# Expert stage: thresholding one head of eight on ScalarE, with GpSimd adding its two parts

## The diff under test

Head 1, the second of the first pair, is no longer thresholded by VectorE. ScalarE writes `relu(score - thr)` in place of the plain copy of this head, then the sign of that into a new array `step1`, and scales `step1` by `thr`. GpSimd adds both parts to head 0: `relu(score - thr) + thr * sign(relu(score - thr))`, which is one addition more for each tile (`ADDS` is 7 instead of 6). ScalarE's copies of the first pair wait for `thr_ready`, and VectorE forms a column `nthr` with the negated threshold. TensorE's wait for the second pair is now for one thresholded head and for ScalarE's four writes. On GpSimd the product with the hidden values moves behind the third addition. Semaphore counts follow.

```diff
--- before.py
+++ after.py
@@ -22,6 +22,8 @@
 EPS = 1e-5
 
 EH, NK, TOPK = 8, 32, 16
+KEPT = EH - 1
+ADDS = 7
 NE = NK * NK
 EB = NE // P
 
@@ -186,7 +188,7 @@
         kept_ready, added_ready, turnA_ps, turn_ps = count("kept_ready added_ready turnA_ps turn_ps")
         high_ready, cut_ready, low_ready, cand_ready = count("high_ready cut_ready low_ready cand_ready")
         reach_ready, slack_ready, best_ready, cut2_ready, last_ready = count("reach_ready slack_ready best_ready cut2_ready last_ready")
-        off_ready, thr_ready = count("off_ready thr_ready")
+        off_ready, thr_ready, sign_ready, step_ready = count("off_ready thr_ready sign_ready step_ready")
 
         hc_ready, qk1_ps, v1_ps, qk_ready, v_ready = count("hc_ready qk1_ps v1_ps qk_ready v_ready")
         score_ps, score_ready, ctx_ps, ctx_done, x3_done = count("score_ps score_ready ctx_ps ctx_done x3_done")
@@ -215,6 +217,8 @@
         cand = sb("cand", [P, EH, CAND])
         cand2 = sb("cand2", [P, EH, CAND])
         thr = sb("thr", [P, 2, EH])
+        nthr = sb("nthr", [P, 2])
+        step1 = sb("step1", [P, NE])
         reach = sb("reach", [P, EH])
         slack = sb("slack", [P, EH])
 
@@ -445,24 +449,28 @@
 
             def peer(t, u, off, left, lead):
 
-                pool.wait_ge(kept_ready, t * EH + (START + 2))
+                pool.wait_ge(kept_ready, t * KEPT + (START + 1))
+                pool.wait_ge(pair_ready, t * 16 + (START + 4))
                 add_heads(t, 1, head_s[0], head_s[0], head_s[1])
+                pool.wait_ge(step_ready, t + (START + 1))
+                pool.wait_ge(added_ready, t * ADDS + (START + 1))
+                add_heads(t, 2, head_s[0], head_s[0], step1[:, :])
+                pool.wait_ge(kept_ready, t * KEPT + (START + 3))
+                add_heads(t, 3, head_s[2], head_s[2], head_s[3])
                 if lead >= 1:
                     hidden_weights(t - 1, 1 - u)
-                pool.wait_ge(kept_ready, t * EH + (START + 4))
-                add_heads(t, 2, head_s[2], head_s[2], head_s[3])
                 if lead >= 2:
                     pool.wait_ge(turnA_ps, t + (START - 1))
-                pool.wait_ge(added_ready, t * 6 + (START + 2))
-                add_heads(t, 3, quad[u][0], head_s[0], head_s[2])
-                pool.wait_ge(kept_ready, t * EH + (START + 6))
-                add_heads(t, 4, head_s[4], head_s[4], head_s[5])
-                pool.wait_ge(kept_ready, t * EH + (START + 8))
-                add_heads(t, 5, head_s[6], head_s[6], head_s[7])
+                pool.wait_ge(added_ready, t * ADDS + (START + 3))
+                add_heads(t, 4, quad[u][0], head_s[0], head_s[2])
+                pool.wait_ge(kept_ready, t * KEPT + (START + 5))
+                add_heads(t, 5, head_s[4], head_s[4], head_s[5])
+                pool.wait_ge(kept_ready, t * KEPT + (START + 7))
+                add_heads(t, 6, head_s[6], head_s[6], head_s[7])
                 if lead >= 2:
                     pool.wait_ge(turn_ps, t + (START - 1))
-                pool.wait_ge(added_ready, t * 6 + (START + 5))
-                add_heads(t, 6, quad[u][1], head_s[4], head_s[6])
+                pool.wait_ge(added_ready, t * ADDS + (START + 6))
+                add_heads(t, 7, quad[u][1], head_s[4], head_s[6])
 
             rounds(pool, peer)
             hidden_weights(NT - 1, 1)
@@ -675,13 +683,26 @@
                 act.wait_ge(hidw_ready, t + (START - 1))
                 A.activation(gelu_s[:, u, :], PS[:, 5 * CH:7 * CH], ACT.Gelu).then_inc(gelu_ready, 1)
 
-            def copy_pairs(t, p):
-
-                act.wait_ge(added_ready, t * 6 + (START - 6 + (3 if p < 2 else 6)))
+            def copy_pairs(t, p, u):
+
+                act.wait_ge(added_ready, t * ADDS + (START - 3 if p < 2 else START))
+                if p == 0:
+                    act.wait_ge(thr_ready, t + (START + 1))
                 for n in range(2):
                     for j in range(2):
+                        dst = head_s[2 * p + j][:, n * CH:(n + 1) * CH]
                         act.wait_ge(pair_ps, t * 16 + (START + 4 * p + 2 * n + j + 1))
-                        A.copy(head_s[2 * p + j][:, n * CH:(n + 1) * CH], bank(2 * j + n)).then_inc(pair_ready, 1)
+                        if p == 0 and j == 1:
+                            ins = A.activation(dst, bank(2 * j + n), ACT.Relu, bias=nthr[:, u:u + 1])
+                        else:
+                            ins = A.copy(dst, bank(2 * j + n))
+                        ins.then_inc(pair_ready, 1)
+
+            def step_of_one(t, u):
+                act.wait_ge(pair_ready, t * 16 + (START + 4))
+                A.activation(step1[:, :], head_s[1], ACT.Sign).then_inc(sign_ready, 1)
+                act.wait_ge(sign_ready, t + (START + 1))
+                A.activation(step1[:, :], step1[:, :], ACT.Identity, scale=thr[:, u, 1:2]).then_inc(step_ready, 1)
 
             def copy_weights(t):
                 act.wait_ge(turn_ps, t + (START + 1))
@@ -700,18 +721,19 @@
             def peer(t, u, off, left, lead):
                 if left >= 2:
                     copy_xn(t + 2, u, off + 2 * TILE)
-                copy_pairs(t, 0)
+                copy_pairs(t, 0, u)
+                step_of_one(t, u)
                 if left >= 2:
                     copy_sim(t + 2, u)
-                copy_pairs(t, 1)
+                copy_pairs(t, 1, u)
                 if left >= 1:
                     copy_simT(t + 1, 1 - u)
                 if lead >= 1:
                     copy_weights(t - 1)
-                copy_pairs(t, 2)
+                copy_pairs(t, 2, u)
                 if left >= 1:
                     gelu(t + 1, 1 - u)
-                copy_pairs(t, 3)
+                copy_pairs(t, 3, u)
 
             rounds(act, peer)
             copy_weights(NT - 1)
@@ -1017,7 +1039,9 @@
             def pair_sums(t, u, p):
 
                 pe.wait_ge(simT_ready, t + (START + 1))
-                pe.wait_ge(kept_ready, t * EH + (START + 2 * p))
+                pe.wait_ge(kept_ready, t * KEPT + (START + max(2 * p - 1, 0)))
+                if p == 1:
+                    pe.wait_ge(pair_ready, t * 16 + (START + 4))
                 plain(pe)
                 for n in range(2):
                     for j in range(2):
@@ -1034,7 +1058,7 @@
 
             def turn_quad(t, u, g):
 
-                pe.wait_ge(added_ready, t * 6 + (START + 3 * (g + 1)))
+                pe.wait_ge(added_ready, t * ADDS + (START + (4, 7)[g]))
                 for e in range(EB):
                     ins = add(PS[:, 5 * CH + e * P:5 * CH + (e + 1) * P], quad[u][g][:, e * P:(e + 1) * P],
                               ident[:, :], start=(g == 0 and e % 4 == 0))
@@ -1076,7 +1100,7 @@
                     experts_out(t - 1, left >= 1)
 
             rounds(pe, peer)
-            pe.wait_ge(kept_ready, START + EH * NT)
+            pe.wait_ge(kept_ready, START + KEPT * NT)
             deviations(2, range(0, 2), lambda c: chunk_of(XT, c))
             turn_quad(NT - 1, 1, 0)
             turn_quad(NT - 1, 1, 1)
@@ -1486,12 +1510,14 @@
                 V.scalar_tensor_tensor(out=cutoff[:, :], in0=slack[:, :], scalar=-ROUNDING, in1=top[:, :, TOPK - 1],
                                        op0=ALU.mult, op1=ALU.add).then_inc(off_ready, 1)
                 dve.wait_ge(off_ready, t + (START + 1))
+                dve.wait_ge(step_ready, t + (START - 1))
+                V.tensor_scalar(nthr[:, u:u + 1], cutoff[:, 1:2], 0.0, -1.0, ALU.max, ALU.mult)
                 V.tensor_scalar(thr[:, u, :], cutoff[:, :], 0.0, None, ALU.max).then_inc(thr_ready, 1)
 
             def keep(t, u, p):
                 if p == 0:
                     dve.wait_ge(thr_ready, t + (START + 1))
-                for j in range(2):
+                for j in range(2 if p else 1):
                     h = 2 * p + j
                     dve.wait_ge(pair_ready, t * 16 + (START + 4 * p + 3 + j))
                     V.scalar_tensor_tensor(out=head_s[h], in0=PS[:, 2 * j * CH:2 * (j + 1) * CH], scalar=thr[:, u, h:h + 1],
```

## What the kernel has to compute

```python
inv = rsqrt(mean(x * x, axis=-1, keepdims=True) + EPS)
x_norm = x * inv * norm_w
q = (x_norm @ wq).reshape(B, T, HEADS, 2, DIM_KEY)          # HEADS = 8
sim = einsum('bthpd,hkpd->pbthk', q, keys)                  # 32 keys a side
s1, i1 = top_k(sim[0], K)                                   # K = 16
s2, i2 = top_k(sim[1], K)
all_idx = i1[..., :, None] * NUM_KEYS + i2[..., None, :]
all_scores = s1[..., :, None] + s2[..., None, :]
final_scores, pk = top_k(all_scores.reshape(..., K * K), K)
final_idx = take_along_axis(all_idx, pk, axis=-1)
hidden = einsum('btd,bthkd->bthk', x_norm, expert_down[final_idx])
hidden = gelu(hidden, approximate=False) * relu(final_scores)
out = einsum('bthk,bthkd->btd', hidden, expert_up[final_idx])
```

## Where the time went without the edit

| what | value |
|---|---|
| median of 3 runs | 998.01 us (993.82 to 998.97) |
| the profiled execution, its time | 998.5 us |
| span of its profile | 996.7 us |
| TensorE busy in the span | 822.9 us (83%) |
| VectorE busy | 755.4 us (76%) |
| ScalarE busy | 600.3 us (60%) |
| GpSimd busy | 486.2 us (49%) |
| busy in one tile of the expert stage (303.87 to 325.55, 21.68 us) | TensorE 17.13, VectorE 20.71, ScalarE 11.52, GpSimd 16.42 us |

### One profiled run, no edit

The page is one execution under the profiler, slowest core; times in us unless marked ns, Lnnn a source line. Parts: engine busy times, 40 slices in busy tenths (PEclk is TensorE's granted clock), DMA queues, the critical chain, the costliest instruction groups (busy, mean ns, idle before and its releaser), DMA issues.

```text
span 996.7 us, 17642 instructions
## 1 busy us (share of the span) xinstructions
PE 822.9 (83%) x5004; PEld 530.4 (53%) x5004; DVE 755.4 (76%) x2830; ACT 600.3 (60%) x1515; POOL 486.2 (49%) x375
## 2 busy tenths in 40 slices
PE   5667778787787877767868999998986999999987
PEld 3524455555554545446625666666433766666633
DVE  1938899999999999722258999998236899999523
ACT  3665545455554555426576788777634777877652
POOL 4003677767777776853024555553034455555100
PEclk9677999999999999987998999999988999999989
DMA  6600000000000000000000000000000000000001
GB/s 216 186 0 0 1 2 1 0 1 0 0 0 0 0 0 0 1 1 0 1 0 1 1 0 0 0 0 1 0 1 0 2 0 0 0 0 1 1 1 42
DMA packets 17692, 11.55 MB, mean 12 GB/s; under 512 B 6083, under 2 KB 16749, under 8 KB 17517
## 3 DMA queue, kind: packets, MB, share of 16 engines
q1 hardware_dynamic: 15932, 11.02, 3.5%
q10 hardware_dynamic: 1712, 0.01, 0.1%
HBM read 9.98 MB, written 1.05 MB: 11 GB/s over the span
## 4 chain that ended last, share of the span: by engine, by line
PE 37%; DVE 25%; ACT 20%; issue 14%; POOL 1%; DVEq 1%; DMA 1%; SPq 0%; ACTq 0%; POOLq 0%
PE PS L915 26%; DVE arena L1497 12%; ACT arena L821 8%; PE PS L1195 4%; ACT arena L684 4%; PE PS L919 4%; DVE nmx L1623 3%; DVE arena L1591 2%; PE PS L1162 2%; DVE cand L1479 2%; ACT arena L834 1%; ACT rstd L577 1%; DVE PS L1483 1%; ACT rstd L580 1%; DVE arena L1593 1%
## 5 line engine op out<-in xcount | busy, mean ns | idle before, releaser
L684 ACT COPY arena<-PS 128x512 f32<-128x512 f32 x256 | 131.8, 599 | 143.3 <-PE PS L915 143.3
L438 POOL TENSOR_TENSOR arena<-arena 128x1024 f32<-128x1024 f32 x64 | 151.0, 2359 | 113.1 <-DVE arena L1497 113.1
L915 PE MATMUL PS<-ZA,ZB 64*128 64x512 f32 x512 | 132.9, 635 | 80.1 <-DVE arena L1497 54.6
L1497 DVE SCALAR_TENSOR_TENSOR arena<-PS,thr,arena 128x1024 f32<-128x1024 f32 x128 | 158.5, 1279 | 26.5 <-ACT arena L684 23.7
L821 ACT ACTIVATE arena<-PS,nmx 128x192 f32<-128x192 f32 x256 | 103.7, 431 | 35.0 <-DVE nmx L1623 35.0
L915 PEld LDWEIGHTS PS<-ZA,ZB 64*128 64x128 f32 x512 | 51.1, 192 | 121.4 <-issue 121.4
L495 POOL TENSOR_TENSOR arena<-arena 128x512 f32<-128x512 f32 x64 | 64.6, 1010 | 100.2 <-ACT arena L798 97.4
L501 POOL TENSOR_TENSOR arena<-arena,rr 128x512 f32<-128x512 f32 x32 | 52.4, 1638 | 87.7 <-ACT rr L811 87.7
L438 POOL TENSOR_TENSOR rotL<-arena 128x1024 f32<-128x1024 f32 x32 | 75.4, 2357 | 2.8
L915 PE MATMUL PS<-wqkv_s,hc 128*128 128x512 f32 (+1 forms) x160 | 67.7, 536 | 8.5 <-ACT arena L798 3.2
L1640 DVE TENSOR_SCALAR arena<-arena,rinv 128x192 f32<-128x192 f32 x256 | 68.0, 329 | 1.1
(11 more groups left out here) (205 smaller groups left out, 1938.8 us busy)
## 6 DMA issues: line engine op xcount, KB each, us to landing
rot_s<-in_rotary SPq DMA_DIRECT2D x1, 2048.0 KB
wqkv_s<-in_L_ffn_wqkv SPq DMA_DIRECT2D x1, 1536.0 KB
x_tok<-in_L_attn_x SPq DMA_DIRECT2D x4, 256.0 KB, 4.3
rotL<-in_L_ffn_wq SPq DMA_DIRECT2D x1, 1024.0 KB, 7.6
out<-x_tok SPq DMA_DIRECT2D x4, 256.0 KB, 2.3
wmod_s<-in_L_wmod SPq DMA_DIRECT2D x2, 384.0 KB, 5.5
w_s<-in_L_ffn_w SPq DMA_DIRECT2D x1, 682.0 KB
arena<-in_L_ffn_expert_down SPq DMA_DIRECT2D x1, 512.0 KB, 9.4
```

The source lines that it names most:

```text
L438: nc.gpsimd.tensor_tensor(out, a, b, ALU.add).then_inc(added_ready, 1)
L684: A.copy(head_s[2 * p + j][:, n * CH:(n + 1) * CH], bank(2 * j + n)).then_inc(pair_ready, 1)
L915: return nc.tensor.matmul(o, w, m, start=start, stop=stop)
L1497: V.scalar_tensor_tensor(out=head_s[h], in0=PS[:, 2 * j * CH:2 * (j + 1) * CH], scalar=thr[:, u, h:h + 1], in1=head_s[h], op0=ALU.is_ge, o ...
```

## A guess before measuring

The prediction took a nearly tied ring of VectorE against TensorE and ScalarE, 5.35 us a turn, as the bound. A loss of 1.3 us in 16 tiles, 21 us, on 998 us led to 1019.5 us, range 1010 to 1033.

## On the chip

Change in run time: +2.0%.

The changed kernel takes 1015.39 us (median of 4 runs, 1014.85 to 1017.03), the kernel before 996.94 us beside it (median of 4). The ratio is 1.0196, with a 95% interval of 1.0175 to 1.0218: slower by 18.4 us. The prediction was 1019.5 us. The mean granted clock of TensorE is nearly the same in both profiles (0.948 before, 0.950 after), so it isn't the clock.

What follows compares the result with a forecast made beforehand.

Steps and rivals of the forecast that it cites:

- Copies, thresholding and matmuls form a ring that is nearly tied: In each tile VectorE thresholds a head pair, TensorE refills, ScalarE copies; 5.35 us a turn, VectorE busy nearly all of it.
- VectorE now waits for about three copies behind its thresholds: First pair of a tile: ScalarE's copies wait for the thresholds, so VectorE starts about three copies, 1.6 us, after them.
- From the end of the thresholds to the second pair about 6.65 us: Hand-over, four copies, sign, scaling and L667 copy on ScalarE, then VectorE 1.6 us behind: near 6.65 us, before 5.38.
- TensorE is ready 4.3 us after the thresholds: Before the second pair: TensorE ready by 4.3 us, ScalarE's copies start near 5.05 us, so ScalarE ends this wait last.
- The remaining turns of the ring stay at 5.35 us: The tile's other turns of thresholding, refill and copies were to keep their length of 5.35 us.
- GpSimd's added pass fits its idle time: GpSimd's extra addition in each tile, 2.4 us, was to fit into time in which GpSimd is idle.
- Sign needs no other function table than gelu: On ScalarE; the slow-side rival, sign needing another table, meant two loads a tile and past 1050 us, at one in twelve.
- A loss of 1.3 us in each of 16 tiles, 21 us: The later second pair was to cost 1.3 us a tile, times 16 tiles, 21 us in all.
- The strongest way to the other side: First pair's copies not held up, scaling hidden behind VectorE's sorting: 1.2 us a tile back, about 980 us; faster held 0.05.

## Afterwards

### Why the kernel got slower, and what the prediction had right and wrong

**The main cause.** ScalarE's copies of a tile's first pair were made to wait for VectorE's thresholds, and ScalarE then did the sign and the scaling ahead of the copies of the second pair. Both lie in series between the end of the thresholds and VectorE's second pair. That stretch went from 5.38 to 6.66 us, in a loop where each engine's order is fixed, and a tile of the expert stage went from 21.68 to 23.02 us. The kernel took 1015.4 instead of 996.9 us (ratio 1.0196, 1.0175 to 1.0218).

**What shows it.** With the copies of the head that VectorE still thresholds put ahead of the wait (and VectorE waiting for these two alone), the changed kernel took 998.8 us (ratio to the kernel before 1.0016, 0.9996 to 1.0037). With the sign and the scaling put into later idle times of ScalarE, GpSimd's addition of the scaled part moved back to match, and the wait kept, it took 1012.2 us. With both, 982.8 us (ratio 0.9858, 0.9825 to 0.989). The two don't add: 16.6 and 3.2 us alone, 32.6 us together, since each hides behind the other. The wait is the larger, but without moving the added work as well the change only breaks even. The wait alone, put into the kernel before, cost 36.5 us (1034.4 against 997.9 us), 1.8 us in most tiles and more in those where TensorE's clock fell.

**The prediction, step by step.**

- *Copies, thresholding and matmuls form a ring that is nearly tied, and VectorE is busy nearly all of a tile.* Right. VectorE was busy for 20.71 of 21.68 us; in the changed kernel it is 19.58 of 23.02 us.
- *VectorE now waits for about three copies behind its thresholds.* Right in place and size: it waits 1.93 us; the forecast had 0.2 for the hand-over and 1.6 for three copies.
- *From the end of the thresholds to the second pair about 6.65 us.* Right to 0.06: the thresholds end 0.05 us later behind the fourth pair (5.65 instead of 5.60 us), and from there the trace has 6.66 us (290.42 to 297.08). Term by term: 0.05 and 0.18 for the second threshold column and the hand-over (forecast 0.2), 2.28 for the four writes (forecast 2.05; the two rectified ones take 0.69 to 0.71 us, a plain copy 0.59), 1.09 to the scaling (1.1), 1.05 to the copy of key scores (1.1 to 1.4), 0.47 for that (0.5), and 1.59 to VectorE (1.6). The two misses of any size, 0.2 us too little and up to 0.3 us too much, cancel; that the sum is right to 0.06 us is in part luck.
- *TensorE is ready 4.3 us after the thresholds, so ScalarE ends the wait for the second pair.* Right as to who is last: ScalarE starts these copies 5.07 us after the thresholds (295.49). Where sign and scaling were moved later, the copies did wait for TensorE and started after 4.59 us (312.20 to 316.79), so TensorE was put 0.3 us too early, without effect here.
- *The remaining turns of the ring stay at 5.35 us.* Right: the next two start 5.35 us apart (297.08, 302.43, 307.78).
- *GpSimd's added pass fits its idle time.* Right: GpSimd is busy for 18.72 of 23.02 us in a tile, and has 1% of the chain that ended last, as in the kernel before. It does come nearer: ScalarE's gelu now waits 1.5 us for it, off the path.
- *Sign needs no other function table than gelu.* It was held at eleven in twelve, and holds: ScalarE has 32 instructions more than before, two for each tile, and the same 17 table loads.
- *A loss of 1.3 us in each of 16 tiles, 21 us.* This step missed. The tiles that pay in full are 13, and the span grew by 16.4 us. (998 and 21 us are 1019; the last 0.5 us of the forecast of 1019.5 has no term behind it.)

The tiles in the trace: busy times of the first two tiles, before and then after, and the start of the last thresholding of the stage, before and after.

```profile
83.53:108.68 25.15, 16.67 (x54) 7.99 (x55) 20.45 (x116) 10.32 (x20) 13.66 (x6) 0.73 0.00 1
108.68:130.40 21.72, 17.47 (x105) 11.46 (x104) 20.72 (x118) 11.75 (x22) 15.13 (x8) 1.00 0.00 1
...
429.72 2.48 DVE L1497 SCALAR_TENSOR_TENSOR arena<-PS,thr,arena 128x1024 f32<-128x1024 f32 x2 [4.10 <-ACT arena L684]
```

```profile
84.45:108.19 23.74, 16.45 (x56) 7.90 (x56) 19.32 (x116) 12.96 (x23) 16.38 (x7) 0.78 0.00 1
108.19:131.24 23.05, 18.91 (x119) 12.88 (x117) 19.60 (x118) 13.71 (x24) 18.82 (x9) 1.00 0.00 1
...
446.44 2.48 DVE L1523 SCALAR_TENSOR_TENSOR arena<-PS,thr,arena 128x1024 f32<-128x1024 f32 x2 [3.11 <-ACT arena L698]
```

The stage's last thresholding starts 16.7 us later (446.44 against 429.72). Of that, the start of the stage gives 0.9 us and the 13 tiles in the middle 17.1 us (1.32 each). The first tile, in which TensorE has a low granted clock in both kernels (0.73 and 0.78), is 1.4 us *shorter*; why is not shown. The last but one, in which ScalarE has no key scores to copy in that place, pays 0.8 us (22.46 against 21.71), and the last one, with nothing to sort for a next tile, is 0.7 us shorter. Counting the tiles by their form, 13 full ones at 1.3 us and 0.8 us for the one without that copy of 0.5 us, would have given about 17.7 us. Of the 18.4 us between the medians, 16.4 are seen in the two profiles; the rest is within what single runs of a kernel differ by (993.8 to 999.0 us before).

- *The strongest way to the other side: the copies not held up and the added work hidden, 1.2 us a tile back and about 980 us.* Its condition is what the change lacks, and the direction was right: 982.8 us with head 0's copies ahead of the wait and the added work in later idle times. The size of the step was not: a middle tile got 0.83 us shorter (20.85 against 21.68), since TensorE, which had been idle for 0.80 us before the second pair's matmuls, had no idle time left there. That the whole still came near 980 is in part luck: in that profile the first tile took 21.90 instead of 25.15 us, at a granted clock of 0.92 instead of 0.73.

A page of the Trainium skill bears on the sizes of the two new passes. The Trainium skill, "ScalarE: Activation LUTs", section "What ACT_TABLE_LOAD costs", gives an ACTIVATE instruction with immediate operands 186 ns and 0.833 ns an element, and some 93 ns more for each operand that is a column; by it sign over 1024 elements would be an estimated 1.04 us and the scaling by a column of thresholds 1.13 us. The trace agrees: 1.06 and 1.15 us. The same page of the Trainium skill, section "Table sets: the hidden batching unit", says that cheap functions such as relu, copy and identity are in every set. The trace agrees for these, with 17 table loads in both kernels, and shows the same for sign beside gelu.

### What to carry to other kernels

When work is moved off the busiest engine, look at what the new place needs before it can start: here one operand (a threshold) that comes at the very end of the busy engine's round, so that a copy which used to hide behind that round fell behind it. Put every step that doesn't need the late operand ahead of the wait, and put added work into the receiving engine's idle times, not in front of what the loop waits for next; either alone left the change at no gain or worse (998.8 and 1012.2 us), both together made it a gain (982.8 against 997.9 us). Look also at how much idle time the next engine of the loop has: taking 1.2 us off VectorE shortened a tile by 0.83 us, because TensorE had only 0.80 us to give. For the sum, follow the path from the late operand to the next turn of the loop and count first and last rounds by their own form.

### What the hardware showed that was not expected

TensorE's clock fell in some tiles behind a gap that left it alone in others. With the wait alone in the kernel before, the TensorE gaps that were read before the second pair are 2.60 us long. Nine of the 13 middle tiles took 23.5 us, and those of them that were read show a granted clock of 1.00 (2.4 GHz). Three show a mean of 0.87 to 0.93 and took 24.8 to 25.4 us, with eight matmuls in 3.40 to 3.79 instead of 1.99 us behind the gap; one more took 24.0 us, at 0.93. In the changed kernel the gap there is 1.66 us in the middle tiles, and the granted clock is 1.00 from the second tile to the last but one. In its last two tiles the gap is 2.33 us: the eight matmuls took 1.99 us behind the first (408.73) and 3.67 us behind the second (431.18). Why one tile lost the clock and the next, with the same gap, did not, stays open.
